# Batches of the layer norm in the long-head rounds: when they are normalised and in which PSUM bank they are turned

## The diff under test

Three things move. VectorE normalises a batch at the end of an item, two items ahead of the one that turns it (before: in the item just ahead, behind the parts of its own batch). In the rounds first, leave and enter the batch is turned in the key/query bank, which is free once the low part of the last key or query tile is made; the context goes ahead of the key or query tile in these items, on all three engines, and that tile waits for the scaling. In the last round the batch stays in the other bank, is turned one item sooner, and at the end of the item (10 and 11), where the value tiles are missing; ScalarE and VectorE take it up in the item behind. The number of instructions is the same.

```diff
@@ -274,7 +274,8 @@
         O_STEPS = [n for n in range(ITEMS) if OTHER_AT[n][0] == "o"]
         AHEAD_KQ, AHEAD_V = 4, 5
         NORM_OF = {"first": 2, "enter": 3, "leave": 3, "last": 4}
-        TURN_AT = {"first": {3: 2, 4: 3}, "leave": {11: 0, 12: 1}, "enter": {3: 2, 4: 3}, "last": {11: 0, 12: 1}}
+        NORM_AT = {"first": {1: 2, 2: 3}, "leave": {9: 0, 10: 1}, "enter": {1: 2, 2: 3}, "last": {9: 0, 10: 1}}
+        TURN_AT = {"first": {3: 2, 4: 3}, "leave": {11: 0, 12: 1}, "enter": {3: 2, 4: 3}, "last": {10: 0, 11: 1}}
         MLP_AHEAD = {14: 0, 15: 1}
 
         def head_of(m):
@@ -440,6 +441,9 @@
 
         def other_bank():
             return ps_proj[:, OTHER_BANK, :]
+
+        def turn_bank(s):
+            return other_bank() if s == 4 else kq_bank()
 
         def halves(k):
             return ps_proj[:, k % 2, :].rearrange("p (c t) -> p c t", c=2)
@@ -584,8 +588,8 @@
                 for n in range(ITEMS):
                     if n + 1 < ITEMS or which != "last":
                         normalise(it * ITEMS + (n + 2 + SEED), (n + 1) % LIVE)
-                    if n + 2 in TURN_AT.get(which, {}):
-                        b = TURN_AT[which][n + 2]
+                    if n in NORM_AT.get(which, {}):
+                        b = NORM_AT[which][n]
                         first_deviations(norm, b, b if norm == 2 else b + 1)
                     for u in SPLIT_AT.get(n - 1, ()):
                         split_lo(it, ROUND_L1A + 1, u)
@@ -718,7 +722,7 @@
 
             def batch_scaled(s, b):
 
-                L, src = LN[s], other_bank().rearrange("p (c t) -> p c t", c=DC)
+                L, src = LN[s], turn_bank(s).rearrange("p (c t) -> p c t", c=DC)
                 name = ("ln0a", "ln0b", "ln1a", "ln1b", "ln1c")[s]
                 act.wait_ge(L.turned, b + 1)
                 for c in range(DC):
@@ -952,13 +956,16 @@
                 late = which in ("leave", "last")
                 norm = NORM_OF.get(which)
                 for n in range(ITEMS):
-                    b_turned = TURN_AT.get(which, {}).get(n)
+                    b_turned = TURN_AT.get(which, {}).get(n - 1 if which == "last" else n)
                     if n + 1 < ITEMS or which != "last":
                         exps(it, n + 1)
                     if b_turned is not None:
                         batch_scaled(norm, b_turned)
                     act.wait_ge(A1.turned, it * ITEMS + (n + 1 + SEED))
                     nc.scalar.activation(pt_hi[:, n % 2, :], ps_trans[:, :], ACT.Copy).then_inc(A1.pt_hi, 1)
+                    turning = b_turned is not None and which != "last"
+                    if turning:
+                        context_hi1(it, which, n - 1)
                     if has_kq(which, n):
                         w, j, h = KQ_AT[n]
                         act.wait_ge(A1.score, it * ITEMS + (read_by(j, h) + (ITEMS if n >= 12 else 0) + SEED))
@@ -967,7 +974,7 @@
                         kq_hi_of(w, j, h, kq_bias(w, which, it, n), kq_bank())
                     if b_turned is not None:
                         batch_hi(norm, b_turned)
-                    if n or which != "first":
+                    if not turning and (n or which != "first"):
                         context_hi1(it, which, n - 1)
                     if which == "last" and n in MLP_AHEAD:
                         mlp_gelu(MLP_AHEAD[n])
@@ -1431,6 +1438,10 @@
                     dve.wait_ge(A1.pt_hi, it * ITEMS + (n + 1 + SEED))
                     nc.vector.tensor_tensor(pt_lo[:, n % 2, :], ps_trans[:, :], pt_hi[:, n % 2, :].bitcast(f32),
                                             ALU.subtract).then_inc(A1.pt_lo, 1)
+                    b_turned = TURN_AT.get(which, {}).get(n - 1 if which == "last" else n)
+                    turning = b_turned is not None and which != "last"
+                    if turning:
+                        context_lo1(it, which, n - 1)
                     if has_kq(which, n):
                         w, j, h = KQ_AT[n]
                         dve.wait_ge(A1.kq_hi, kq_count(it, n))
@@ -1441,12 +1452,10 @@
                             odd_values_lo(v_count(it, m + ITEMS) - NT, OTHER_AT[m][1])
                         elif m >= 0 and has_other(which, m):
                             odd_values_lo(v_count(it, m), OTHER_AT[m][1])
-                    if n or which != "first":
+                    if not turning and (n or which != "first"):
                         context_lo1(it, which, n - 1)
-                    if n in TURN_AT.get(which, {}):
-                        batch_norm_lo(norm, TURN_AT[which][n])
-                    if n + 1 in TURN_AT.get(which, {}):
-                        batch_normalised(norm, TURN_AT[which][n + 1])
+                    if b_turned is not None:
+                        batch_norm_lo(norm, b_turned)
                     if which == "last" and n in MLP_AHEAD:
                         mlp_parts(MLP_AHEAD[n])
                     if has_other(which, n):
@@ -1467,6 +1476,8 @@
                             if (late and n in (8, 9)) or (which == "enter" and n in (0, 1)):
                                 dve.wait_ge(A1.acc, out_count(it, n))
                                 statistics(norm, t % B)
+                    if n in NORM_AT.get(which, {}):
+                        batch_normalised(norm, NORM_AT[which][n])
 
             rounds(dve, long_round)
             mlp_parts(2)
@@ -1784,6 +1795,8 @@
                     w, j, half = KQ_AT[n]
                     if which == "first" and n == 0:
                         pe.wait_ge(FFN[0].acc, NT - 1)
+                    elif n in turns and which != "last":
+                        pe.wait_ge(LN[norm].h32, turned_h32(norm, turns[n]))
                     else:
                         pe.wait_ge(A1.kq_lo, kq_count(it, n - 1))
                     if w == "k" and (n < 4 or n >= 12):
@@ -1797,8 +1810,8 @@
                 def other_tile(n):
 
                     w, t = OTHER_AT[n]
-                    if n in turns:
-                        pe.wait_ge(LN[norm].h32, turned_h32(norm, turns[n]))
+                    if which == "last" and n - 1 in turns:
+                        pe.wait_ge(LN[norm].h32, turned_h32(norm, turns[n - 1]))
                     else:
                         other_free(n)
                     if w == "v":
@@ -1827,8 +1840,10 @@
                 def batch_turned(n):
 
                     L, b = LN[norm], turns[n]
-                    dst = other_bank().rearrange("p (c t) -> p c t", c=DC)
-                    if n - 1 in turns and not has_other(which, n - 1):
+                    dst = turn_bank(norm).rearrange("p (c t) -> p c t", c=DC)
+                    if which != "last":
+                        pe.wait_ge(A1.kq_lo, kq_count(it, n - 1))
+                    elif n - 1 in turns:
                         pe.wait_ge(L.h32, turned_h32(norm, turns[n - 1]))
                     else:
                         other_free(n)
@@ -1842,15 +1857,20 @@
                 for n in range(ITEMS):
                     if n + 2 < ITEMS or which != "last":
                         scores(it, n + 2)
-                    if n in turns:
+                    turning = n in turns and which != "last"
+                    if turning:
                         batch_turned(n)
                     transposes(it, n)
+                    if turning:
+                        context(it, n - 1)
                     if has_kq(which, n):
                         kq_tile(n)
                     if which == "last" and n in MLP_AHEAD:
                         mlp_first(MLP_AHEAD[n])
-                    if n or which != "first":
+                    if not turning and (n or which != "first"):
                         context(it, n - 1)
+                    if n in turns and which == "last":
+                        batch_turned(n)
                     if has_other(which, n):
                         other_tile(n)
```

## The program it belongs to

```python
def _forward(x, xf_1, xf_2, ...):            # B, Q, D = 4, 256, 256; H = 16 heads of K = 128
    h = _layer_norm(x, ln1_scale, ln1_offset)
    x = x + _cross_attention(h, xf_1, ...)   # 256 keys and one learned key
    h = _layer_norm(x, ln2_scale, ln2_offset)
    x = x + _cross_attention(h, xf_2, ...)
    h = _layer_norm(x, ln_mlp_scale, ln_mlp_offset)
    return x + gelu(h @ w_fc1 + b_fc1) @ w_fc2 + b_fc2
```

## Where the time went without the edit

| | before |
|---|---|
| profiled execution, its own time / its span | 866.99 / 865.2 us |
| granted clock of TensorE | 0.994 |
| TensorE busy | 811.1 us (94%) |
| VectorE busy | 599.4 us (69%) |
| ScalarE busy | 534.3 us (62%) |
| GpSimd busy | 375.5 us (43%) |
| share of TensorE in the chain that ended last | 77% |
| starts of matmuls in a row, 512 columns wide / 256 wide | 0.23 / 0.12 us apart |
| parts of a key or query tile: ScalarE qt_hi, then VectorE qt_lo (means) | 690, 751 ns |
| scaling of a turned batch, ScalarE L725 (x2, mean of one) | 562 ns |

### Profiler output for the unedited kernel

One profiled execution on the slowest core, in us unless ns is written; L12 is line 12 of the kernel. 1 busy time (PEld: TensorE's weight loads), 2 busy tenths in 40 slices (PEclk: granted clock), 3 DMA queues, 4 the chain that ended last, 5 costly groups with the idle time before them and its releaser, 6 DMA issues.

```text
span 865.2 us, 18224 instructions
## 1 busy us (share of the span) xinstructions
PE 811.1 (94%) x6128; PEld 726.4 (84%) x6128; DVE 599.4 (69%) x1169; ACT 534.3 (62%) x1235; POOL 375.5 (43%) x607
## 2 busy tenths in 40 slices
PE   5789988978899999999999899999999999998998
PEld 4567777767799999999999798999999999997798
DVE  6777776464777767677677777776676776777764
ACT  4566464644676767667666676767676676666631
POOL 4362231744453445335445654553454344436430
PEclk9999999999999999999999999999999999999999
DMA  5520001100010101001030100110020001001000
GB/s 172 204 91 2 2 2 38 50 2 0 14 37 26 33 18 51 24 12 47 14 111 13 50 24 14 38 49 27 13 62 13 24 16 45 26 23 40 1 25 25
DMA packets 18073, 31.89 MB, mean 37 GB/s; under 512 B 2513, under 2 KB 6098, under 8 KB 17746
## 3 DMA queue, kind: packets, MB, share of 16 engines
q1 hardware_dynamic: 17138, 26.77, 10.0%
q10 hardware_dynamic: 864, 4.19, 1.3%
HBM read 29.91 MB, written 1.05 MB: 36 GB/s over the span
## 4 chain that ended last, share of the span: by engine, by line
PE 77%; DVE 10%; ACT 4%; issue 4%; SPq 2%; DMA 1%; POOL 1%; DVEq 0%; ACTq 0%; POOLq 0%
PE ps_proj L1490 15%; PE ps_proj L1491 15%; PE ps_proj L1492 15%; PE ps_trans L1515 6%; PE ps_score L1490 4%; PE ps_score L1492 4%; PE ps_score L1491 4%; PE ps_ctx L1490 3%; PE ps_ctx L1491 3%; PE ps_ctx L1492 3%; DVE shift L1171 2%; DMA w_raw<-in_weights 1%; DVE xn L1042 1%; PE ps_score L1615 1%; SPq L502 1%
## 5 line engine op out<-in xcount | busy, mean ns | idle before, releaser
L554 POOL TENSOR_SCALAR probs<-probs,rden 128x257 f32<-128x257 f32 x256 | 120.7, 486 | 314.8 <-DVE rden L1070 314.1
L961 ACT ACTIVATE pt_hi<-ps_trans 128x512 fp32r<-128x512 f32 x128 | 76.7, 599 | 71.8 <-PE ps_trans L1515 71.3
L740 ACT ACTIVATE probs<-ps_score,nmax 128x257 f32<-128x257 f32 x256 | 118.4, 472 | 0.9 <-issue 0.8
L1432 DVE TENSOR_TENSOR pt_lo<-ps_trans,pt_hi 128x512 fp32r<-128x512 f32 x128 | 88.3, 690 | 37.7 <-ACT pt_hi L961 36.5
L525 POOL TENSOR_TENSOR w_lo<-w_raw,w_hi 128x512 fp32r<-128x512 f32 x72 | 97.3, 1357 | 19.0 <-ACT w_hi L701 19.0
L1257 DVE SCALAR_TENSOR_TENSOR qt_lo<-ps_proj,cols,qt_hi 128x512 fp32r<-128x512 f32 x64 | 48.1, 751 | 58.0 <-ACT qt_hi L836 58.0
L1064 DVE TENSOR_REDUCE nmax<-ps_score 128x2 f32<-128x514 f32 x128 | 86.7, 678 | 0.2 <-PE ps_score L1492 0.2
L1257 DVE SCALAR_TENSOR_TENSOR kt_lo<-ps_proj,cols,kt_hi 128x512 fp32r<-128x512 f32 x64 | 48.0, 751 | 54.7 <-ACT kt_hi L836 54.6
L1490 PE MATMUL ps_proj<-ht_hi,w_lo 128*128 128x512 f32 (+1 forms) x192 | 80.3, 418 | 5.0 <-DVE ht_lo L1058 3.2
L836 ACT ACTIVATE qt_hi<-ps_proj,cols 128x512 fp32r<-128x512 f32 x64 | 44.1, 690 | 58.4 <-PE ps_proj L1492 52.5
L836 ACT ACTIVATE kt_hi<-ps_proj,cols 128x512 fp32r<-128x512 f32 x64 | 44.1, 690 | 54.8 <-PE ps_proj L1492 53.6
(11 more groups left out here) (197 smaller groups left out, 2554.6 us busy)
## 6 DMA issues: line engine op xcount, KB each, us to landing
w_raw<-in_weights SPq DMA_DIRECT2D x86, 256.0 KB, 2.7
x_sb<-in_x SPq DMA_DIRECT2D x4, 256.0 KB, 3.3
ct_raw<-in_ctxt SPq DMA_DIRECT2D x4, 256.0 KB, 3.6
vrow<-in_vrows ACTq DMA_DIRECT2D x1, 1024.0 KB, 4.9
vtmp<-in_vrows ACTq DMA_DIRECT2D x1, 1024.0 KB, 7.8
vrow<-in_vrows ACTq DMA_DIRECT2D x1, 768.0 KB, 3.6
xn<-in_vrows ACTq DMA_DIRECT2D x1, 768.0 KB, 5.8
rows<-in_rows SPq DMA_DIRECT2D x1, 640.0 KB, 5.8
```

The source lines that it names most:

```text
L554: last = nc.gpsimd.tensor_scalar(e, e, rden[:, slot, c:c + 1], 1.0, ALU.mult, ALU.mult)
L740: last = nc.scalar.activation(probs[:, slot, c, 0:KEYS1], score_banks(n, KEYS1)[:, c, :], ACT.Exp, bias=nmax[:, slot, c:c + 1], accum_out= ...
L961: nc.scalar.activation(pt_hi[:, n % 2, :], ps_trans[:, :], ACT.Copy).then_inc(A1.pt_hi, 1)
L1432: nc.vector.tensor_tensor(pt_lo[:, n % 2, :], ps_trans[:, :], pt_hi[:, n % 2, :].bitcast(f32), ALU.subtract).then_inc(A1.pt_lo, 1)
```

## Forecast, written ahead of the run

TensorE was taken to set the pace: 12.3 us of turn waits plus 0.9 of score wait, less 3 and 1, is 9.2; less 0.7 for VectorE, 8.5 us saved, giving 858.2 us, range 854 to 863.5.

## On the chip

Faster: a run takes 1.1% less time than it did.

The kernel after takes 859.33 us, median of 5 runs (856.14 to 859.59), against 866.69 us, median of 5 runs too (863.98 to 868.29). The ratio is 0.989, 95% interval 0.987 to 0.9909. The forecast was 858.2 us (854 to 863.5).

A forecast was written before the change was run, and what follows sets the result against it.

The forecast's parts named there:

- TensorE is gapless in these rounds: Long-head rounds: TensorE, busy 94% of the span, is otherwise nearly gapless, so what leaves the turns' 12.3 us should leave the time.
- the key/query bank, being free earlier: Six turns of first, leave and enter: this bank is free earlier than the other; 0.2 to 0.4 us of 1.34 stays.
- the rows are ready an item sooner: Six turns of first, leave and enter: normalised rows come an item sooner; waits for rows were 5.6 us over eight turns.
- 0.5 us each is left or comes new: Six turns of first, leave and enter: remaining and new waits of 0.5 us per turn, 3 us in six.
- the context covers the key/query tile's wait for the scaling: Key/query tile in turning items: its new 1.02 us wait is covered by transposes and context but for some 0.3 us.
- only 1 us is left of the turns' waits and of the scores' wait for the query tile: Last round: the turn at the end of item 10 removes most waits and fills the scores' gap; 1 us left.
- VectorE's longer items cost 0.7 us: Items with statistics and normalisation: VectorE's grow to some 5.8 us against TensorE's 4.8, so 0.7 us is taken off.

## Looking back

### Why the time fell by 1.1%, and where the prediction was right and wrong

The main cause is the order of VectorE's queue, not the bank. In the kernel before, a batch was normalised behind the low parts of the key/query tile and the context, and ahead of the instruction that empties the other bank, so TensorE's turn of a batch waited behind both. With the normalisation moved alone, bank and turns untouched, the kernel took 858.16 us (ratio 0.9885); with bank and turns moved alone it took 869.51 us (ratio 1.0018); with both, 859.33 us (0.989). With the normalisation kept in the item just ahead of the turn, but moved ahead of the low parts, it took 857.58 us (0.987).

Of the 9.6 us that the eight rounds lost between the two traces, 8 us or so are less waiting. The other 1.5 us or so are TensorE's clock: in the last round its waits fell by 3.2 us, from 5.2 to 2.0, and the round by 4.7. In the kernel before, TensorE had waited 3.31 us when its granted clock stood at 0.51 from 794.3 to 797.8 us, the lower of its two levels (1.2 GHz) for nearly all of it; in the last round of the kernel after, it stands at 1.00. The timed runs point the same way: 30 runs of the kernel before have a mean granted clock of 0.990, and eight runs with the normalisation moved alone (at the end of an earlier item, or ahead of the low parts) one of 0.995. A long wait does not always bring such a stretch: the kernel before waits 2.44 us in round leave, with the clock at 1.00 behind it.

The chain that ended last in the kernel before shows how the queue made rows late, here for the second turn of the last round, which waited 0.98 us (start, us, what; xn is the rows, L1838 the turn):

```profile
798.70 0.64 ACT qt_hi L836
799.34 0.11 ACT ht_hi L732
799.45 0.36 issue
799.81 0.47 ACT cx_hi L948
800.28 0.02 issue
800.30 0.04 DVE cx_lo L1418
800.34 0.05 issue
800.39 0.05 DVEq L1040
800.44 0.27 issue
800.71 0.68 DVE ht_lo L1049
801.39 0.66 DVE xn L1042 x2
802.04 0.14 issue
802.18 0.63 PE ps_proj L1838 x4
```

The rows need only x and its statistics, which were there an item before. But in the queue they stood behind cx_lo, ht_lo and the query tile's parts, which need products of this very item from TensorE and ScalarE: TensorE waited for VectorE, which had waited for TensorE. The kernel after makes the rows of this batch an item sooner, behind the low part of that item's context (VectorE's timeline):

```profile
790.50 0.48 DVE L1425 SCALAR_TENSOR_TENSOR cx_lo<-ps_ctx,cols,cx_hi 128x256 fp32r<-128x256 f32 x1
791.11 1.60 DVE L1049 TENSOR_SCALAR xn<-x_sb,mv,rstd 128x256 f32<-128x256 f32 x2
792.62 0.15 DVE L1077 RECIPROCAL rden<-sums 128x2 f32<-128x2 f32 x1
```

and its turn follows without a wait (TensorE's timeline):

```profile
792.85 0.63 PE L1853 MATMUL ps_proj<-ident,xn 128*128 128x128 f32 x4
794.68 0.39 PE L1501 MATMUL ps_score<-kt_hi,qt_lo 128*128 128x258 f32 x1 [1.20 <-DVE qt_lo L1264]
```

Point by point:

- That TensorE is gapless in these rounds, so that waits at the turns are time of the kernel: right in the main. The waits at eight turns fell from 12.3 to 1.5 us, and the eight rounds from 603.2 to 593.6 us. By rounds the two do not match: in first, leave and enter TensorE's waits fell by 6.3 us and the rounds by 5.1; in the last the waits fell by 3.2 us and the round by 4.7, the rest being the clock.
- That the key/query bank, being free earlier, relieves the turns of first, leave and enter: this step failed. In the two halves of the change, the bank alone changed those three rounds by +0.2 us (-1.5 us at best, by estimate, without a stretch of low clock in leave), and the order alone by -4.4 us of the -5.1 that both bring. The wait put down to the bank's emptying was in good part one for the normalisation ahead of it in the same queue. Moved behind the emptying instead, the normalisation left the time as it was (ratio 0.9994) and all 12.6 us of waits were put down to the rows.
- That the rows are ready an item sooner, as a reason for the gain: not needed. With the normalisation kept in the item just ahead of the turn, but ahead of the low parts, the kernel took 857.58 us (ratio 0.987). It is what stands ahead of it in the queue that counts, not the item.
- That in the six turns of first, leave and enter 0.5 us each is left or comes new, 3 us in all: right in size. Their turns waited 8.1 us before and the rounds lost 5.1, so 3.0 stay. The trace shows 1.8 us of them as waits: two of turns (0.21 and 0.52 us), one of a key/query tile (0.27) and three of scores (0.28, 0.26, 0.28). The other 1.2 us are starts of matmuls that lie further apart with no wait shown. That the context covers the key/query tile's wait for the scaling was right: with the context behind the tile the six tiles waited 4.3 us and the kernel took 861.62 us.
- That in the last round only 1 us is left of the turns' waits and of the scores' wait for the query tile: too low. Its first turn still waits 0.78 us for rows, and the scores' wait, which the turn was to fill, grew from 0.93 to 1.20 us, 2.0 us together (with the next point's 0.7 us the forecast left 1.7). The turn's new place is not shown to be worth anything: the round takes 70.11 us before and 65.42 after, and 65.39 with the turn in its old place and the normalisation ahead of the low parts.
- That VectorE's longer items cost 0.7 us: near in size, and found in one place. In the last round of the kernel after VectorE's queue has hardly a gap from 788 to 796 us. The query tile's high part is ready at 793.10 us, but its low part starts at 793.89, behind a pair of normalised tiles that took 1.60 us in place of 0.73. That makes 0.8 us of the scores' wait (an estimate from these starts).
- A cause that was not seen: two of eight pairs of tiles took 1.77 us in place of 0.73 since GpSimd's w_lo (a low part of weights) ran over them. With those splits moved off, the waits at the turns fell from 2.44 to 1.39 and from 3.31 to 2.27 us. So about 2.1 us of the 12.3 were a collision. The change leaves it for these two pairs, and meets it again in the pairs behind (1.20 and 1.60 us): no turn waits for those, but the scores just named do.
- The other cause that was not seen is the 1.5 us of TensorE's clock in the last round.

The forecast took about 5.1 us out of first, leave and enter, and 3.5 us, with VectorE's 0.7 us off, out of the last round: 8.5 us after rounding. Those rounds lost 5.1 and 4.7. The size of the waits was right, and the 1.1 us that the trace has above the forecast are covered by the 1.5 us of the clock. In part this is luck: the 3 us left in the three rounds are made of other pieces than those reckoned, and their gain was laid to the bank as much as to the rows, where VectorE's order alone brings 4.4 us of it.

What stays open: with the normalisation moved alone the other bank still costs five turns 4.0 us of waits, while the whole change is no faster. In the three rounds of first, leave and enter the whole change has 2.1 us less of waits than that kernel, and 1.5 us of it go into starts of matmuls that lie further apart, with no wait that says why. By the rounds' lengths the bank is then worth 0.9 us in leave and 0.5 in enter and loses 0.7 in first, differences that no timed comparison here resolves. Open too is what, beside the wait ahead of it, brings on a stretch of low clock.

### What to carry to other kernels

When an engine waits for another at a hand-over, read the other's queue upwards from the instruction named: an item that needs nothing recent (here, normalised rows) but stands behind ones that do is late by their whole chain. Move it to where its queue runs ahead, and try that alone before banks or orders of the bottleneck engine are rearranged. The name of the last releaser tells which instruction ended the wait, not which one made it long: `tmp` (the emptying of the other bank) and `xn` (the normalised rows) changed places when the normalisation was moved behind the emptying, two lines of code, at the same 12 us. Read the granted clock beside a long wait of TensorE too; it can hold time that no list of waits shows.

### What the runs showed of the hardware that was not expected

VectorE's tensor_scalar from SBUF to SBUF, two tiles of 128x256, took 0.73 us on its own and 1.77 us where GpSimd's tensor_tensor of 128x512 (1.26 us) began 0.04 us after it; the longest single tile was 1450 ns against a median of 404, as the rows of xn in items 10 and 11 of round leave, before, show (min/median/max in ns):

```profile
L1042 DVE TENSOR_SCALAR xn<-x_sb,mv,rstd x4: 401/404/1450, 485.4 to 493.3; 128x256 f32<-128x256 f32 x4
```

With the splits moved off, the same rows read:

```profile
L1043 DVE TENSOR_SCALAR xn<-x_sb,mv,rstd x4: 403/406/407, 487.0 to 494.0; 128x256 f32<-128x256 f32 x4
```

The first tile took all of the delay and ended at 486.83, 0.15 us after GpSimd's instruction (486.68); the second kept its 0.40 us. In the kernel after, the pair at 791.11 does the same: its first tile takes 1.27 us and ends at 792.38, 0.15 us after a w_lo that ran from 790.94 to 792.23. GpSimd's instruction, 1.26 us, was not slowed: no other w_lo in the trace is shorter. In the Trainium skill, page "SBUF — State Buffer", section "Who interferes with whom", a port pair of SBUF is shared by the two engines, a tensor_scalar can take it in one of its modes, and whoever comes first holds it for the whole instruction while "the other **fully blocks** (not throttle)". On the block the trace agrees: the delay ends with GpSimd's instruction and GpSimd's is as short as ever, which a shared rate would not give. On who comes first the records do not bear the rule out: VectorE's tile starts 0.04 us ahead of GpSimd's instruction and is the one that waits, though so small a distance is near what spans of GpSimd can tell. A delay of 1.1 us shows in a tensor_tensor with both inputs in SBUF, v_lo, in item 9 of round leave, before; its other instances run in about 0.68 us:

```profile
479.37 1.80 DVE L1244 TENSOR_TENSOR v_lo<-tmp,v_hi 128x512 fp32r<-128x512 f32 x1
...
479.34 3.01 POOL L525 TENSOR_TENSOR w_lo<-w_raw,w_hi 128x512 fp32r<-128x512 f32 x2
```

TensorE's clock was no term of the forecast's sum. In the traces of the kernel before and of the runs that kept its long waits, stretches of 3.5 us with a granted clock of 0.51 stand behind waits of 0.98 to 4.01 us, and matmuls 256 columns wide start 0.21 us apart there in place of 0.12. In the kernel before the one such stretch cost 1.5 us, a sixth of what the change brought.
